# Joining of tiles to nodes: the maxima subtracted by TensorE in PSUM, the exponential taken from there

**Trace summary.** The page is one execution under the profiler, slowest core; times in us unless marked ns, Lnnn a source line. Parts: engine busy times, 40 slices in busy tenths (PEclk is TensorE's granted clock), DMA queues, the critical chain, the costliest instruction groups (busy, mean ns, idle before and its releaser), DMA issues.

```text
span 3116.5 us, 33890 instructions
## 1 busy us (share of the span) xinstructions
PE 2036.7 (65%) x6500; PEld 813.3 (26%) x6501; DVE 2393.3 (77%) x4667; ACT 766.5 (25%) x1167; POOL 1240.8 (40%) x1330
## 2 busy tenths in 40 slices
PE   0002777777777777777777760166637888787888
PEld 0001333333333333333333320022211222222233
DVE  3644878888888888888888859998899999888800
ACT  2130323232332323233233310133310011111212
POOL 4063777777777777777777730000000000000000
PEclk9999999999999999999999985599978999899987
DMA  3332111111111111111111120166620000000000
GB/s 132 128 125 67 44 46 49 46 51 43 51 48 46 49 46 51 45 50 48 46 51 49 46 89 0 51 187 182 184 86 4 1 1 0 0 0 0 0 1 3
DMA packets 85670, 167.14 MB, mean 54 GB/s; under 512 B 29980, under 2 KB 44905, under 8 KB 84446
## 3 DMA queue, kind: packets, MB, share of 16 engines
q1 hardware_dynamic: 44136, 103.71, 10.0%
q0 software_dynamic: 38352, 35.64, 6.0%
q10 hardware_dynamic: 3138, 27.34, 2.1%
HBM read 101.36 MB, written 66.13 MB: 54 GB/s over the span
## 4 chain that ended last, share of the span: by engine, by line
POOL 34%; issue 24%; PE 22%; DVE 11%; DMA 6%; DVEq 1%; POOLq 1%; SPq 1%; ACT 0%; ACTq 0%
POOL hb L534 29%; PE quad L725 12%; DMA md<-group_sums 4%; PE quad L763 3%; DVE mt L1239 2%; PE bank L693 2%; DVE hot_key L1336 1%; PE quad L721 1%; PE quad L726 1%; POOL srow L480 1%; POOL estc L516 1%; DVE md L1258 1%; DVE hot_lo L1335 1%; POOL er L505 1%; POOL idxi L530 1%
## 5 line engine op out<-in xcount | busy, mean ns | idle before, releaser
L534 POOL DMA_INDIRECT hb<-x_table,idxi x888 | 980.0, 1104 | 320.1 <-issue 236.8
L626 PE MATMUL bank<-em,identf 128*128 128x512 f32 x1776 | 948.0, 638 | 89.7 <-ACT spb L868 82.3
L1176 DVE TENSOR_TENSOR em<-quad,hb 128x1024 f32<-128x1024 f32 x444 | 524.8, 1219 | 287.9 <-DMA hb<-x_table,idxi 267.4
L725 PE MATMUL quad<-hot_key,hot_lo 128*128 128x500 bf16 x1260 | 459.8, 399 | 31.6 <-DVE hot_key L1336 1.2
L616 PE MATMUL quad<-wst,eft 100*128 100x512 bf16 x888 | 283.6, 424 | 293.7 <-DVE em L1176 293.5
L1336 DVE TENSOR_SCALAR hot_key<-iota_key,key_s 128x500 bf16<-128x500 f16 x1260 | 437.3, 347 | 0.0
L626 PEld LDWEIGHTS bank<-em,identf 128*128 128x128 f32 x1776 | 334.8, 203 | 357.3 <-issue 216.2
L1335 DVE TENSOR_SCALAR hot_lo<-iota_lo,lo_s 128x128 bf16<-128x128 f16 x1260 | 316.0, 251 | 75.1 <-PE quad L725 74.5
L857 ACT ACTIVATE em<-em 128x1024 f32<-128x1024 f32 x222 | 234.6, 1057 | 227.0 <-DVE em L1213 218.3
L1184 DVE TENSOR_TENSOR em<-em 128x1024 f32<-128x1024 f32 x222 | 270.4, 1218 | 0.0
L1213 DVE TENSOR_TENSOR em<-em,spb 128x1024 f32<-128x1024 f32 x222 | 262.1, 1222 | 3.8
(11 more groups left out here) (264 smaller groups left out, 1819.0 us busy)
## 6 DMA issues: line engine op xcount, KB each, us to landing
md<-group_sums SPq DMA_DIRECT2D x136, 384.0 KB, 3.0
group_sums<-spb SPq DMA_DIRECT2D x111, 384.0 KB, 2.5
edge_rows<-rows ACTq DMA_DIRECT2D x8, 2490.2 KB
hb<-x_table,idxi POOLq DMA_INDIRECT x888, 2.4
ef_in<-in_edge_attr ACTq DMA_DIRECT2D x8, 781.2 KB
fence<-fence_d SPq DMA_DIRECT2D x1, 3840.2 KB, 11.4
blk<-edge_rows,estc POOLq DMA_INDIRECT x112, 3.1
srow<-dst_rows,found_i POOLq DMA_INDIRECT x25, 6.2
```

The lines of the kernel that those rows point to most:

```text
L534: pool.indirect_dma_start(hb[:, b, j, :], None, x_table, bass.IndirectOffsetOnAxis(ap=idxi[:, b, j:j + 1], axis=0)).then_inc(h_in[b], 16)
L626: mm = pe.matmul(bank[5][:, :], identf[:, :], em[:, b, j, :, :, :].rearrange("p i a o -> p (i a o)"), start=(j == 0), stop=(j == G - 1))
L725: pe.matmul(bank[b % 4][:, 0:CW], hot_lo[:, q, :], hot_key[:, q, :], start=False, stop=False).then_inc(hot_used, 1)
L1176: dve.tensor_tensor(em[:, b, 2 * q:2 * q + 2, :, :, :].rearrange("p j i a o -> p (j i) (a o)"), quad[:, 2 * q % 4:2 * q % 4 + 2, :].rearra ...
```

**Old kernel.**

| what | before |
|---|---|
| median of 3 runs, lowest to highest | 3122.85 us, 3116.11 to 3124.9 |
| the profiled execution: its time, its span | 3118.32 us, 3116.5 us |
| busy in the span: TensorE, VectorE, ScalarE, GpSimd | 65%, 77%, 25%, 40% |
| 2150 to 2250 us: busy TensorE, its weight loads, VectorE, ScalarE | 66%, 29%, 88%, 39% |
| the same stretch: granted clock, share and rate of the DMA engines | 0.96, 0.60, 182 GB/s |
| load of a tile (`md<-group_sums`), 136 of 384 KB, issue to landing | 3.0 us |

**Reference program.**

```python
w_m = (efeat @ W_msg + b_msg).reshape(E, in_f, -1)      # 100000 x 16 x 16
w_a = (efeat @ W_attn + b_attn).reshape(E, in_f, -1)
h_src = feat[src][:, :, None]
e1, e2 = w_m * h_src, w_a * h_src
seg_max = segment_max(e2, dst)
ex = exp(e2 - seg_max[dst])
denom = segment_sum(ex, dst)
ft = segment_sum(e1 * ex / denom[dst], dst)
x = layernorm(feat + ft.sum(axis=1))
...                                                     # two graph convolutions, log_softmax, layernorm
```

**Change tried.** The subtraction leaves VectorE. TensorE first multiplies the groups' own maxima (`md`, 256 columns) by a negated identity, and then adds the turned maxima to the same bank of PSUM by products with the identity that are no longer transposes. ScalarE reads the bank and takes the exponential with a scale of -1. VectorE makes the negated identity once, ahead of the stage. On TensorE the maxima of step k + 1, not k + 2, now stand ahead of the nodes' product of step k, and they wait for the tile's load.

```diff
+            def over_max(k, b, i):
+
                 pe.wait_ge(mc_done, k + 1)
-                ge(pe, sub_done, k - 3)
+                pe.wait_ge(md_in[b], 16 * (i + 1))
+                ge(pe, wexp_done, k - 3)
+                pe.matmul(bank[b][:, 0:C], minus_ident[:, :], md[:, b, 0:C], start=True, stop=False)
                 for h in range(2):
-                    mm = pe.transpose(bank[b][:, h * P:(h + 1) * P], mc[:, b, h, :], identf[:, :])
+                    mm = pe.matmul(bank[b][:, h * P:(h + 1) * P], mc[:, b, h, :], identf[:, :], start=False, stop=(h == 1))
                 mm.then_inc(node_max_turned, 1)
...
-            def join(k, b, more=True):
-                if more:
-                    turn_back(k + 2, (b + 2) % 4)
-                to_nodes(k, b)
...
+            pe.wait_ge(scans_ready, 1)
+            over_max(0, 0, 0)
             for k in range(4):
-                join(k, k)
+                over_max(k + 1, (k + 1) % 4, (k + 1) // 4)
+                to_nodes(k, k)
...
             def factors(k, b):
-                act.wait_ge(sub_done, k + 1)
-                act.activation(md[:, b, 0:C], md[:, b, 0:C], ACT.Exp).then_inc(wexp_done, 1)
+                act.wait_ge(node_max_turned, k + 1)
+                act.activation(md[:, b, 0:C], bank[b][:, 0:C], ACT.Exp, scale=-1.0).then_inc(wexp_done, 1)
...
+            link(dve.tensor_scalar(minus_ident[:, :], identf[:, :], -1.0, None, ALU.mult))
             dve.sem_inc(scans_ready, 1)
...
-            def tile_factors(k, b, i):
+            def own_nodes(k, b):
...
-                dve.wait_ge(md_in[b], 16 * (i + 1))
-                dve.wait_ge(node_max_turned, k + 1)
-                dve.tensor_tensor(md[:, b, 0:C], md[:, b, 0:C], bank[b][:, 0:C], ALU.subtract).then_inc(sub_done, 1)
```

More of the change, by code:

```diff
@@ L207, in program @@
         own_hot = sb("own_hot", [P, 4, P], F32, level2)
+        minus_ident = sb("minus_ident", [P, P], F32, level2)
         x1 = sb("x1", [P, NT, F], F32, level2)
@@ L262, in program @@
             max_kept, sums_kept, fence_in, scan_done, back_done, scans_ready, mc_done, node_max_turned,
-            sub_done, wexp_done, wmul_done, own_done, node_ps, node_add, ln_var, ln_sd, x1_ready, hot_ready,
+            wexp_done, wmul_done, own_done, node_ps, node_add, ln_var, ln_sd, x1_ready, hot_ready,
             hot_used, win_ps, win_ev, gin_in, xs_ready, conv_ps, conv_ev, xt_ps, xt_ev, hid_ps, hid_ev, map2,
@@ L275, in program @@
             "max_turned max_kept sums_kept fence_in scan_done back_done scans_ready mc_done node_max_turned "
-            "sub_done wexp_done wmul_done own_done node_ps node_add ln_var ln_sd x1_ready hot_ready hot_used "
+            "wexp_done wmul_done own_done node_ps node_add ln_var ln_sd x1_ready hot_ready hot_used "
             "win_ps win_ev gin_in xs_ready conv_ps conv_ev xt_ps xt_ev hid_ps hid_ev map2 lsm_e lsm_s lsm_l "
@@ L680, in _ @@
                     total(3 * n3 - 3 + b, b, j)
-            def turn_back(k, b):
+            def over_max(k, b, i):
                 pe.wait_ge(mc_done, k + 1)
-                ge(pe, sub_done, k - 3)
+                pe.wait_ge(md_in[b], 16 * (i + 1))
+                ge(pe, wexp_done, k - 3)
+                pe.matmul(bank[b][:, 0:C], minus_ident[:, :], md[:, b, 0:C], start=True, stop=False)
                 for h in range(2):
-                    mm = pe.transpose(bank[b][:, h * P:(h + 1) * P], mc[:, b, h, :], identf[:, :])
+                    mm = pe.matmul(bank[b][:, h * P:(h + 1) * P], mc[:, b, h, :], identf[:, :], start=False, stop=(h == 1))
                 mm.then_inc(node_max_turned, 1)
@@ L693, in to_nodes @@
                 pe.matmul(bank[4 + b][:, :], own_hot[:, b, :], md[:, b, C:3 * C], start=True, stop=True).then_inc(node_ps, 1)
-            def join(k, b, more=True):
-                if more:
-                    turn_back(k + 2, (b + 2) % 4)
-                to_nodes(k, b)
-            for k in range(2):
-                turn_back(k, k)
+            pe.wait_ge(scans_ready, 1)
+            over_max(0, 0, 0)
             for k in range(4):
-                join(k, k)
+                over_max(k + 1, (k + 1) % 4, (k + 1) // 4)
+                to_nodes(k, k)
             with pe.Fori(1, n4 - 1) as i:
                 for b in range(4):
-                    join(4 * i + b, b)
+                    over_max(4 * i + b + 1, (b + 1) % 4, i if b < 3 else i + 1)
+                    to_nodes(4 * i + b, b)
             for b in range(4):
-                join(4 * n4 - 4 + b, b, b < 2)
+                if b < 3:
+                    over_max(4 * n4 - 4 + b + 1, b + 1, n4 - 1)
+                to_nodes(4 * n4 - 4 + b, b)
             pe.wait_ge(zero_ready, 1)
@@ L1269, in add_nodes, with join @@
                 dve.tensor_tensor(node, node, bank[4 + b][:, :], ALU.add).then_inc(node_add, 1)
-            def join(k, b, i):
-                tile_factors(k, b, i)
+            def join(k, b):
+                own_nodes(k, b)
                 if not isinstance(k, int) or k >= 1:
@@ L1278, in _ @@
             for k in range(4):
-                join(k, k, 0)
+                join(k, k)
             with dve.Fori(1, n4) as i:
                 for b in range(4):
-                    join(4 * i + b, b, i)
+                    join(4 * i + b, b)
             scale(4 * n4 - 1, 3)
```

**Outcome.** The kernel needs nearly the same time, 0.39% less.

The changed kernel takes 3105.08 us (median of 13 runs, 3099.47 to 3107.66), and the kernel before took 3116.11 us in 13 runs (3110.52 to 3124.9). The ratio is 0.9961, 95% interval 0.9952 to 0.9971: 0.39% faster, 11 us. The profiled execution has a span of 3103.4 us.

What follows compares the result with a forecast made beforehand. VectorE was taken to bound the joining stage before, buffer reuse (2.0 us) and TensorE (1.9 to 2.1) after. At 2.02 us a step, 136 times 0.10 is 14 us less: 3108 us, between 3088 and 3132.

Steps and rivals of the forecast that it cites:

- VectorE sets the order: Joining stage before the change: VectorE's one-hot, subtraction, scaling and addition, 2.07 us together, set the step of 2.12 us.
- The loop: Joining stage after the change: TensorE needs a buffer two periods after its product, so the period can't go much under 2.0 us.
- the prediction's rule: Joining stage: the time from a product to its buffer's next use spans two periods, so 4.0 / 2 = 2.0 us.
- The forecast gain of 0.10 us a step: Joining stage: the step goes from 2.12 to 2.02 us, over 136 steps 14 us less.
- TensorE's work: Joining stage, per step: 0.85 nodes, 0.43 negated identity, about 0.6 turned maxima: 1.9 us, up to 2.1.
- The way to the other side: Joining stage: TensorE, nothing overlapping, needs 2.25 us a step, ending at 3141 us; slower by over 0.3% had chance 0.22.

**Why the prediction was right in its number and wrong in a step.**

The prediction gave 3108 us, 2.02 us a step; measured were 3105.08 us and 2.04 a step. The direction, the stage and the size came out. The reason it gave for the kernel before did not, and a part of the gain came from a cause that it didn't have.

**The main cause.** The step of the joining stage is set, before and after the change, by a loop around one of the four buffers: a nodes' product ends, SyncE issues the next load into that buffer, the load lands (about 4.0 to 4.1 us after the product), and the buffer has to go through what stands between its landing and the product of the step before it, three steps after the first product. Before, that inner part was the subtraction and the scaling on VectorE and the product, 2.24 us in the mean at a granted clock of 1.00: (4.02 + 2.24) / 3 = 2.09 us a step. After, it is TensorE's maxima and product, 1.99 us: (4.13 + 1.99) / 3 = 2.04, as measured. The inner part lost 0.25 us, the trip gained 0.11, and the difference is worth 0.05 us a step, about 6 us in 136 steps. The stage became 11.4 us shorter in the traces and the medians differ by 11. The other 5 us or so stand where the granted clock of the kernel before fell to 0.50, six times for 3.4 us: its step was 2.12 us with these falls and 2.09 away from them, and the changed kernel's trace has none in the stage.

With a fifth buffer, which lets four steps hold the loop, the kernel went to a ratio of 0.9858 with the change and 0.9856 without it: both came out some 45 us below the kernel before, and the change was worth nothing. That is the strongest evidence that the loop set both steps. With the order on TensorE tightened so that only two steps hold the loop, and no work added, the step went to 3.01 us, and the kernel to a ratio of 1.0386.

**"VectorE sets the order" failed.** The prediction added the lengths of four records to 2.07 us, set them beside the step of 2.12 and took VectorE as full. Records of VectorE overlap, each starting some 0.08 us ahead of the end of the one before it: with five buffers the kernel before needs 1.77 us a step for the same four operations, with VectorE 99.6% busy. The Trainium skill, in "Perfetto Trace Analysis", section "Summary: the profiler window per engine type", says that a VectorE record runs until the acknowledgement of its write. The traces fit that by the overlap of 0.08 us. The profile before had shown that VectorE wasn't full, as 88% busy in 2.12 us is 1.87. Putting an operation of 0.418 us back on VectorE in the changed kernel left a ratio of 0.9973 (0.9963 to 0.9983), against 0.9961 (0.9952 to 0.9971) without it, so most of the gain doesn't hang on VectorE's relief. And in the kernel before, reading the tile's number ahead of SyncE's wait alone gave 0.9951, and at a clock of 1.00 its step was 2.01 us against 2.09, with the same work on VectorE.

**The loop was seen, and its formula was wrong.** The prediction read from the rows that loads were waited for in 58 of 136 steps and that a product lies 3.8 to 4.3 us ahead of the next use of its buffer, and put the floor of the changed kernel at half of that, 2.0 us. The distance was right. But half of the trip isn't the bound: TensorE can reach the buffer two steps later and still wait for it, and the work behind the wait then counts as well. What binds is the whole cycle, the trip plus the work of TensorE behind it over three steps. Here both come to 2.0, as that work (1.99 us) happens to be about half of the trip, so the number was right by luck. With the order on TensorE one step tighter the two part: the prediction's rule would give the whole trip, 4.0 us a step, the cycle gives (4.0 + 2.0) / 2 = 3.0, and 3.01 were measured. The forecast gain of 0.10 us a step was luck in a second way: the 2.12 us that it started from hold the falls of the clock, and at a clock of 1.00 the step fell only from 2.09 to 2.04.

**TensorE's work was sized too high.** The prediction had 1.9 us a step, up to 2.1 where weights are not hidden. Without waits it is 1.74 (0.43 + 0.44 + 0.86, changed kernel with five buffers): the two products of the turned maxima, with their four weight loads, take 0.44 and not the 0.6 that it gave them. After a wait for a load the first product takes 0.69 instead of 0.43, and the 1.99 us of that case is what enters the loop.

**The way to the other side didn't come.** 2.25 us a step supposed that nothing on TensorE overlaps. It does: TensorE, busy 95%, still waited for loads, and with five buffers it made the step in 1.76.

**What stays open.** Why the granted clock fell in the kernel before and not in the changed kernel isn't shown. Ahead of the first fall TensorE had been busy for 64% of 62 us at a clock of 1.00; in the kernel before with the tile's number read early it was busy for 67% from 2010 to 2278 us, and the clock fell once, at the end of the stage. So the share of busy time doesn't tell the two apart. At each fall two nodes' products took 1.64 to 2.07 us instead of 1.12, and the loop was late by some 0.9 us. Each kernel was traced in one execution, so how often the clock fell in the others isn't known, and the 5 us are an estimate from these two traces.

**What to carry to other kernels.**

Where loads go round a ring of buffers, write the loop down before adding up engines: the trip from a buffer's release to its landing, plus the work from there to the release that closes the cycle, divided by the number of steps which that cycle spans in the engines' own order. Compare it with the step before believing any busy share; here an engine at 95% was not the limit, and a fifth buffer was worth four times the change. When only some of the steps show a wait for a load, as 58 of 136 did here, the loads can still set the mean step, since one wait in each turn of the loop is enough. And compare steps at the same granted clock: here nearly half of an 11 us gain stood at a few falls of it.

**What the runs showed of the hardware.**

A load issued earlier landed later. With the tile's number read ahead of the wait, the time from a product's end to the load's start fell from 0.87 us to 0.15 in the chains of the two kernels, but the median from issue to landing rose from 3.1 to 3.6 us, so that the step won only 0.07 us of the expected 0.16 to 0.23. With five buffers it was 3.7, at 226 GB/s against 193 in the changed kernel. That more loads in flight share the DMA engines fits these numbers; no run isolates it.

In the chain of waits of the changed kernel, the reading of the tile's number on SyncE (0.27 + 0.16 us and the gaps) begins only after the product has ended, since it stands behind the wait in SyncE's list. The Trainium skill, in "DMA: Bandwidth & Descriptors", section "Anatomy of one DMA — SWDGE (gpsimd) path", says that a wait on a semaphore stands on the sequencer that issues, ahead of the dispatch. The chain agrees for SyncE: the product ends at 2150.55 us, the reading starts at 2150.71 and the load at 2151.42.

The granted clock had two levels in the joining stage, 1.00 and 0.50 (2.4 and 1.2 GHz). In the kernel before, six falls to 0.50 lasted 3.4 us each, while TensorE was 64% busy ahead of the first; the changed kernel, with TensorE 95% busy, ran at 1.00 from 2010 to 2285 us. The kernel before with the tile's number read early, with TensorE 67% busy, ran at 1.00 too, until one fall at the end of the stage. What sets the falls isn't shown.
